# Last attention of a four-layer kernel: the order of projections, output rows, copy and scaling within a batch

## The diff under test

The same instructions run in another order, on three engines. On TensorE the q and k projection of batch `b + 2` goes ahead of the output-row transposes of batch `b - 1`, and its v projection goes from behind the second transposes to between the values of groups 1 and 2. On ScalarE the copy of the transposed outputs goes behind the third exponentials. On VectorE the scaling of the outputs by the row sums goes behind the second maxima.

```diff
--- before.py
+++ after.py
@@ -701,23 +701,23 @@
                     l3_scores(b, 0)
                     l3_scores(b, 1)
                     l3_scores(b, 2)
+                    if is_batch(b + 2):
+                        l3_project_qk(b + 2)
                     if is_batch(b - 1):
                         l3_output_rows(b - 1)
-                    if is_batch(b + 2):
-                        l3_project_qk(b + 2)
                     l3_scores(b, 3)
                     l3_transposes(b, 0)
                     if is_batch(b - 1):
                         l3_final(b - 1)
                     l3_transposes(b, 1)
-                    if is_batch(b + 2):
-                        l3_project_v(b + 2)
                     if is_batch(b + 1):
                         l3_head_rows(b + 1)
                     l3_transposes(b, 2)
                     l3_values(b, p, 0)
                     l3_transposes(b, 3)
                     l3_values(b, p, 1)
+                    if is_batch(b + 2):
+                        l3_project_v(b + 2)
                     l3_values(b, p, 2)
                     l3_values(b, p, 3)
 
@@ -910,9 +910,9 @@
                         l3_copy_v(b + 1, 1 - p)
                     l3_exponentials(b, 0)
                     l3_exponentials(b, 1)
+                    l3_exponentials(b, 2)
                     if is_batch(b - 1):
                         l3_output_copy(b - 1)
-                    l3_exponentials(b, 2)
                     if is_batch(b + 2):
                         l3_squares(b + 2)
                     l3_prob_highs(b, 0)
@@ -1401,9 +1401,9 @@
                     if is_batch(b - 1):
                         l3_row_sums(b - 1)
                     l3_maxima(b, 0)
+                    l3_maxima(b, 1)
                     if is_batch(b - 1):
                         l3_outputs(b - 1)
-                    l3_maxima(b, 1)
                     l3_maxima(b, 2)
                     if is_batch(b + 1):
                         l3_value_lows(b + 1, 1 - p)
```

## What the kernel has to compute

```python
def _L3_cond_ref(x, emb, W_emb, b_emb, g_norm, W_qkv, g_q, g_k, W_out):
    b, n, dim = x.shape                      # 16, 128, 256
    h, d = 16, dim // 16
    scale_shift = emb @ W_emb + b_emb
    scale, shift = jnp.split(scale_shift, 2, axis=-1)
    xn = _rms_norm(x, g_norm) * (1.0 + scale) + shift
    qkv = xn @ W_qkv
    qkv = qkv.reshape(b, n, 3, h, d)
    q, k, v = jnp.moveaxis(qkv, 2, 0)
    ...
    q = _rms_norm(q, g_q)
    k = _rms_norm(k, g_k)
    logits = jnp.einsum('bhqd,bhkd->bhqk', q, k) * d ** (-0.5)
    attn = jax.nn.softmax(logits, axis=-1)
    o = jnp.einsum('bhqk,bhkd->bhqd', attn, v)
    o = jnp.swapaxes(o, 1, 2).reshape(b, n, dim)
    return o + o @ W_out

x = x + _L0_cond_ref(...)    # attention
x = x + _L1_cond_ref(...)    # GRU over time
x = x + _L2_cond_ref(...)    # RK4 oscillator over time
x = x + _L3_cond_ref(...)    # attention, above
```

## Baseline

| | |
|---|---|
| Time, median of 3 runs | 1272.27 us (1268.02 to 1272.41) |
| Profiled execution, own time | 1274.74 us |
| Span of the profile | 1273.0 us |
| TensorE matmul busy | 1058.7 us (83%) |
| VectorE busy | 1009.0 us (79%) |
| ScalarE busy | 779.9 us (61%) |
| GpSimd busy | 454.2 us (36%) |
| Mean granted TensorE clock | 0.699 of full speed |

### Profiler output for the unedited kernel

How to read it: one execution, slowest core, us unless ns; L and a number is a source line. 1 busy time by engine, 2 the same in 40 slices (tenths; PEclk the granted TensorE clock), 3 DMA queues, 4 the chain that set the end, 5 groups by cost and what they waited for, 6 DMA issues and landing times.

```text
span 1273.0 us, 58404 instructions
## 1 busy us (share of the span) xinstructions
PE 1058.7 (83%) x20209; PEld 803.1 (63%) x20209; DVE 1009.0 (79%) x5919; ACT 779.9 (61%) x4134; POOL 454.2 (36%) x1232
## 2 busy tenths in 40 slices
PE   2998888887988888888888888888888779888887
PEld 1444444443457777777777777777777656666766
DVE  0768888785359999999999999999999447777674
ACT  1568788786246666666666666666666337776664
POOL 2446665653412323232323232323222134433440
PEclk9999999999875555555555555555555568888886
DMA  8000000000000000000000000000000000000000
GB/s 316 17 2 2 2 2 2 2 2 1 1 2 2 0 0 0 0 0 0 0 0 0 0 0 0 0 0 0 0 0 0 1 1 6 13 8 8 11 10 14
DMA packets 10854, 13.48 MB, mean 11 GB/s; under 512 B 6036, under 2 KB 8728, under 8 KB 10648
## 3 DMA queue, kind: packets, MB, share of 16 engines
q1 hardware_dynamic: 10792, 12.67, 2.9%
HBM read 10.57 MB, written 2.10 MB: 10 GB/s over the span
## 4 chain that ended last, share of the span: by engine, by line
DVE 43%; PE 33%; ACT 12%; issue 9%; POOL 1%; DMA 1%; SPq 1%; DVEq 0%; ACTq 0%; POOLq 0%
DVE bank L1184 16%; DVE stage_base L1184 6%; PE bank L460 6%; DVE tanh_lo L1215 5%; DVE cubic L1184 4%; PE bank L638 4%; PE bank L527 3%; DVE q_state L1184 3%; PE bank L439 3%; ACT bank L818 3%; PE bank L668 3%; DVE negmax L1128 3%; ACT tanh_hi L817 2%; ACT probs_t L753 2%; PE bank L661 2%
## 5 line engine op out<-in xcount | busy, mean ns | idle before, releaser
L544 PE MATMUL bank<-tanh_hi,coupling_parts 128*128 128x16 f16 x6144 | 250.4, 176 | 100.2 <-ACT tanh_hi L817 81.2
L544 PEld LDWEIGHTS bank<-tanh_hi,coupling_parts 128*128 128x128 bf16 x6144 | 203.9, 105 | 142.2 <-ACT tanh_hi L817 118.7
L817 ACT ACTIVATE tanh_hi<-bank 128x32 f16<-128x32 f32 x512 | 100.9, 197 | 246.1 <-DVE bank L1184 246.1
L1128 DVE TENSOR_REDUCE negmax<-bank 128x2 f32<-128x512 f32 x256 | 170.5, 688 | 66.2 <-PE bank L439 65.2
L558 PE MATMUL bank<-h_split,w_hh_parts 128*128 128x16 f16 x4608 | 205.6, 175 | 2.4 <-DVE h_split L1211 2.3
L558 PEld LDWEIGHTS bank<-h_split,w_hh_parts 128*128 128x128 bf16 x4608 | 177.6, 105 | 4.2 <-DVE h_split L1211 2.7
L1053 POOL TENSOR_TENSOR p_pairs<-p_terms 128x32 f32<-128x32 f32 x127 | 31.8, 251 | 399.9 <-ACT p_terms L829 399.9
L753 ACT ACTIVATE probs_t<-bank 128x512 f32<-128x512 f32 x256 | 149.0, 601 | 20.0 <-PE bank L444 19.1
L560 PE MATMUL bank<-h_split,w_hh 128*128 128x16 f16 x1536 | 154.1, 174 | 0.0
L1084 POOL TENSOR_TENSOR qk_rstd<-qk_mean,minus_half 128x32 f32<-128x32 f32 x16 | 86.8, 5427 | 127.5 <-DVE qk_mean L1349 127.5
L550 PE MATMUL bank<-tanh_lo,coupling 128*128 128x16 f16 x2048 | 130.7, 174 | 0.6
(11 more groups left out here) (168 smaller groups left out, 2800.6 us busy)
## 6 DMA issues: line engine op xcount, KB each, us to landing
mask_rows<-in_cond_rows_dram SPq DMA_DIRECT2D x4, 512.0 KB, 7.5
SEQ<-in_x_seq_dram SPq DMA_DIRECT2D x1, 2048.0 KB, 14.9
out_dram<-v_batch SPq DMA_DIRECT2D x16, 128.0 KB, 1.7
cand_all<-in_x_cbn_dram SPq DMA_DIRECT2D x3, 512.0 KB, 7.6
w_hh_sb<-in_w_hh_dram SPq DMA_DIRECT2D x1, 768.0 KB
w_ih_sb<-in_w_ih_dram SPq DMA_DIRECT2D x1, 768.0 KB
w_qkv_sb<-in_w_qkv_dram SPq DMA_DIRECT2D x1, 768.0 KB
cand_all<-in_x_cbn_dram SPq DMA_DIRECT2D x2, 256.0 KB, 4.0
```

What stands on the lines that cost most here:

```text
L544: mm(bank[s % 2][:, m * B:(m + 1) * B], coupling_parts[:, part, k, m * 128:(m + 1) * 128], tanh_hi[:, s % 2, k * B:(k + 1) * B], start=(pa ...
L817: activation(tanh_hi[:, s % 2], q_psum(s), ACT.Tanh).then_inc(tanh_hi_ready, 1)
L1128: nc.vector.tensor_reduce(negmax0[:, u % 2, :, j], bank[i % 3][:].rearrange("p (c k) -> p c k", c=KC), AXIS_X, ALU.max, negate=True).then_ ...
```

## Timing with the edit

The kernel now needs 1.5% less time.

| | before | changed |
|---|---|---|
| Time, median | 1272.34 us (1268.02 to 1279.2, 4 runs) | 1252.35 us (1247.87 to 1260.35, 4 runs) |
| Ratio, 95% interval | | 0.9849 (0.9808 to 0.989) |
| Same two kernels again, other runs | 1272.04 us (11 runs) | 1251.26 us (6 runs), 0.98 (0.9741 to 0.9859) |
| Span of the profile | 1273.0 us | 1249.5 us |
| First scores of the last attention to the end | 1043.8 to 1273.0: 229.2 us | 1050.1 to 1249.5: 199.4 us |

The change made the kernel 20 us faster, 1.5%. Medians are taken over all executions, while ratios leave out slow ones (as a rule over 1.5% above the fastest of the same kernel), so a ratio can differ a little from the quotient of the medians beside it. The last attention alone is 29.8 us shorter in the two profiled executions.

The account below looks back on a forecast made before the run. Two engines alternate: TensorE's order sets a batch's first part, VectorE's chain from the fourth maximum to the last low part the second. Saving 1.0 us in each of 13 to 14 batches gave 1272.3 - 13.5 = about 1258.5 us, range 1250 to 1268.

Parts of the forecast that it names:

- its own sum: Last attention: TensorE done about 1.0 us earlier in each of 13 to 14 batches, 1272.3 - 13.5 = about 1258.5 us.
- a cause that the forecast had with the wrong sign: TensorE's clock: denser work loses it more often; four more such stretches end at about 1279 us; slower by over 0.5%: 0.07.
- the v projection would fill 0.9 us: Between values 1 and 2, where TensorE waited 0.9 us: the v projection, 1.03 us, would run there.
- VectorE's 0.70 us wait for the high part of q: Ahead of the head-row transposes: these come about 1.6 us earlier, the wait goes away, VectorE done up to 1.4 us earlier.
- The step that failed: Last attention's batches: the q and k projection was taken at 3.2 us, with 0.87 as the granted clock.
- one stretch of 0.65: One 14 us stretch: granted clock 0.65 instead of 0.87, 87 matmuls instead of 138, about 5 us lost.
- The term that was worth nothing: Ahead of the output-row transposes: q and k projection starts in the 0.63 us wait, score group 3 comes 0.6 us earlier.
- the smaller risk: ScalarE: output copy waits behind the projection, squares and first high part queue behind it, still about 0.3 us earlier than before.

## Afterwards

### Why the gain was forecast, and why it was larger

The time, 1252.35 us, lies in the forecast range, and the direction was right. The gain was 20.0 us where 13.8 were forecast (its own sum, 1.0 us for each of 13 to 14 batches, gives 13.5), and a large part of it has a cause that the forecast had with the wrong sign. In the profiled pair the last attention, the only part that changed, is 29.8 us shorter, over twice the forecast; that the median stayed inside the range is in part luck.

**The main cause.** The v projection went to between the values of groups 1 and 2, and that alone gives all of the gain that the medians show, and 19.8 to 23.4 of the 29.8 us in the profiled executions: with only this moved the kernel took 1244.24 us against 1273.31 on the same chip (ratio 0.977), and 1249.79 against 1272.04 in a second comparison, beside 1251.26 for the full change. With only the other half moved (q and k projection ahead, copy and scaling later) it took 1271.28 us, ratio 0.9988, no difference. The move acts in two ways, and both show in the lengths of batches in the last attention: 13.8 us as a rule before, 11.5 to 11.9 after.

**Order: about 0.6 us a batch.** The forecast said that the v projection would fill 0.9 us in which TensorE waited for the low parts of the probabilities, and that the head rows, freed of it, would come early enough to end VectorE's 0.70 us wait for the high part of q. Both happened. At full clock the old order takes 12.2 us, one batch 12.5 (measured with filler matmuls in that wait), and the order with the v projection moved 11.5 to 11.9; where the clock falls, 13.8 and 12.9 to 13.3.

**Clock: 1.3 to 1.9 us a batch that falls.** Before, TensorE's clock fell to 1.2 GHz in each of the 13 full batches, with a granted clock of 0.53 over the 3.4 us of output rows and projection, and the four projection matmuls took 3.2 us. After the change they take 1.98 us, and none of those 13 batches shows a fall. That the clock is a cause and not a companion is shown by the kernel in the old order with about 1 us of useless matmuls between the values: it has more to do, and its order is the old one, yet it took 1260.73 us against 1273.31 (ratio 0.988, interval 0.977 to 0.999, so only just clear of no change). In its trace the clock held in 6 of 13 batches; five of these took 12.2 us and one 12.5, and the others 13.8 or more, where before every batch took 13.5 or more.

**The step that failed.** The forecast took the 3.2 us of the q and k projection as its cost. They were the cost at mostly half clock, in a stretch with a granted clock of 0.53, hidden in a mean of 0.87 or 0.88 over the batch, which the forecast took as the normal state beside one stretch of 0.65. It put what that one stretch lost at 5 us, from its 87 matmuls in place of 138; the batch around it (1168.52 to 1185.26) was 16.7 us long, about 3 us over the others, and the missing matmuls are those of the batch's two ends, which the 14 us left out. It warned that a denser TensorE would lose its clock more often. The opposite held: with less waiting ahead of the scores the clock stayed up. The sum of 1.0 us a batch should have been about 0.6 for the order and 1.5 for the clock, 2.1 in all, which is what batches of 13.8 before and 11.7 after show: too much for the order, and nothing for the clock.

**The term that was worth nothing.** The forecast let score group 3, and the chain behind it, come 0.6 us sooner, since the q and k projection starts in the 0.63 us wait for the scaled outputs. TensorE does reach score group 3 sooner (3.16 us behind the first scores, and 3.82 at full clock with the projection behind the output rows), but the transposes of the outputs, now behind the projection, feed a copy on ScalarE that stands behind the third exponentials, and TensorE waits 0.72 us for that copy ahead of the final products. The copy starts 4.47 us behind the first scores and no longer 3.47. The forecast named ScalarE the smaller risk, but by the projection and by what queues behind the copy, which it expected 0.3 us earlier than before; that TensorE would wait for the copy itself it did not have. From the first scores to the final products it is 5.08 us with the projection ahead and, at full clock, 4.86 us with it behind. Its one visible use is that, together with the moved v projection, it leaves no fall of the clock, where the v projection alone leaves 6 or 7 in 13 batches; in the profiled executions the last attention is 6.4 and 9.8 us shorter with both, and in medians of six runs that can't be seen. Moved without the v projection it saved nothing at full clock either: 12.5 to 12.8 us a batch, against 12.2 to 12.5 in the old order. Whether it is the earlier projection that does this, or the later copy or scaling, was not tried apart.

**What lowers the clock, and what stays open.** In the old order the fall comes behind values of 17 columns with waits of 0.60 and 0.32 us, scores on 32 rows, and a wait of 0.63 us. With the last wait filled by a useless matmul the clock still fell in all 13 batches (1268.66 us, ratio 0.9997). With it filled by the projection, and the two waits at the values left, it still fell in 7, each time for longer: the granted clock over two batches was 0.88, as before. With work of all 128 rows put between the values it fell in 6 or 7, and with both in none. So both stretches count, and the one at the values seems to count more. Whether it is the idle time or the narrow shape of the values and scores was not separated: no run filled the waits with narrow work. The Trainium skill ("TensorE: Matmul & The Clock Gate", "A second HAM failure mode: psum-queue depth-cycling") tells of a kernel whose clock swung between its two levels on frequent short idle times between groups of matmuls; the trace of the kernel before agrees in so far as the clock fell in every batch with no wait over 0.63 us in the stretch ahead of it, and does not show that the idle times were the reason.

The gain in the profiled pair is 29.8 us in the last attention (its first 15 batches sum to 208.9 us before and 178.3 after, one of 16.7 us before among them). The whole spans of that pair differ by 23.5 us, since the last attention began 6.3 us later in the changed one, and the medians by 20. Most of the executions behind the medians have no trace, so where the rest went isn't shown.

### What to carry to other kernels

Before a matmul's duration goes into a sum, look up the granted clock of its own stretch, not of the whole period: a mean of 0.88 was full clock with one deep fall, on just the costliest matmuls. When TensorE work has no fixed place, put it where TensorE waits or runs narrow matmuls, ahead of the heavy ones; it then fills the wait, and here it also held the clock for what followed. Filling a wait ahead of a hand-over to another engine is worth nothing if the hand-over comes later for it.

### What the runs showed of the hardware

TensorE lost its clock in a kernel in which it was busy in 12.2 of every 14 us, with no single wait longer than 0.63 us. And about 1 us of useless matmuls a batch made the kernel faster by 1.2% (0.1 to 2.3%): the added work sat where TensorE had waited, and each avoided fall gave back 1.6 to 1.9 us. Where the same program sometimes falls and sometimes does not, its batches come in two distinct lengths (11.5 to 11.9 and 12.9 to 13.3 us, with one of 14.8), and two profiled executions of one program had 6 and 7 falls in 13 batches, at different places. That this is a reason why its runs scatter is likely and not shown.
